# Layer-two mix by 64-column products, and the last batch's stores issued between the loads of tiles 8 to 15

**Profiler page.** One profiled execution on the slowest core, in us unless ns is written; L12 is line 12 of the kernel. 1 busy time (PEld: TensorE's weight loads), 2 busy tenths in 40 slices (PEclk: granted clock), 3 DMA queues, 4 the chain that ended last, 5 costly groups with the idle time before them and its releaser, 6 DMA issues. The chain is left out here.

```text
span 2441.6 us, 99790 instructions
## 1 busy us (share of the span) xinstructions
PE 1904.9 (78%) x37528; PEld 1313.3 (54%) x37528; DVE 1909.5 (78%) x3642; ACT 1619.3 (66%) x3237; POOL 1031.4 (42%) x1021
## 2 busy tenths in 40 slices
PE   0396658888885666778777788657799999999967
PEld 0124447777774435777777777523354544545432
DVE  6799988999996997666756666686588888888875
ACT  0399977888886997777767777546555555555532
POOL 0002027999995102556655556300244344444411
PEclk9998669999997666989989889889999999999988
DMA  2104786555551677434433334120222222222210
GB/s 56 13 5 112 166 186 126 123 124 122 122 123 45 142 170 171 88 78 85 89 73 83 80 77 85 37 83 13 98 79 82 86 77 77 88 80 78 72 55 17
DMA packets 435611, 217.70 MB, mean 89 GB/s; under 512 B 301259, under 2 KB 404843, under 8 KB 435304
## 3 DMA queue, kind: packets, MB, share of 16 engines
q1 hardware_dynamic: 433320, 213.68, 36.7%
q10 hardware_dynamic: 2112, 1.36, 0.4%
HBM read 161.97 MB, written 52.96 MB: 88 GB/s over the span
## 5 line engine op out<-in xcount | busy, mean ns | idle before, releaser
L849 PE MATMUL pQ<-QM,QX 128*128 128x64 f16 (+1 forms) x5760 | 545.6, 218 | 14.4 <-issue 14.4
L847 PE MATMUL pQ<-neigh_lo,QX 128*128 128x32 f16 (+1 forms) x5760 | 534.1, 191 | 16.7 <-issue 16.7
L847 PEld LDWEIGHTS pQ<-neigh_lo,QX 128*128 128x128 f16 x5760 | 505.6, 105 | 21.4 <-issue 18.5
L849 PEld LDWEIGHTS pQ<-QM,QX 128*128 128x128 f16 x5760 | 496.9, 105 | 16.6 <-issue 16.2
L706 POOL TENSOR_TENSOR QT<-small,mx 128x450 f32<-128x450 f32 x384 | 365.4, 952 | 229.7 <-DVE mx L768 228.7
L713 POOL TENSOR_TENSOR QT<-QT,R 128x450 f32<-128x450 f32 x384 | 365.7, 952 | 76.4 <-DVE R L781 66.6
L768 DVE TENSOR_REDUCE mx<-small 128x15 f32<-128x450 f32 x384 | 225.6, 588 | 136.8 <-ACT small L960 136.7
L960 ACT ACTIVATE small<-pQ 128x450 f32<-128x450 f32 x384 | 208.8, 544 | 149.5 <-PE pQ L849 146.3
L966 ACT ACTIVATE onehot<-pQ 128x480 f32<-128x480 f32 (+1 forms) x384 | 295.2, 769 | 4.7 <-PE pH L875 3.0
L1931 POOL TENSOR_TENSOR MT<-cb,decay 128x512 f32 (+1 forms) x128 | 163.5, 1298 | 247.9 <-PEq L1699 150.1
L979 ACT ACTIVATE QT<-QT 128x450 f32<-128x450 f32 x384 | 223.7, 583 | 58.5 <-POOL QT L706 58.2
(11 more groups left out here) (361 smaller groups left out, 3843.3 us busy)
## 6 DMA issues: line engine op xcount, KB each, us to landing
scratch_q<-QT SPq DMA_DIRECT2D x128, 360.0 KB, 5.6
QM<-scratch_q SPq DMA_DIRECT2D x192, 240.0 KB, 2.7
QX<-scratch_q SPq DMA_DIRECT2D x768, 60.0 KB, 2.4
Wg<-in_in_proj SPq DMA_DIRECT2D x64, 256.0 KB, 2.6
Wh<-in_in_proj SPq DMA_DIRECT2D x64, 256.0 KB, 2.8
Wo<-in_out_proj SPq DMA_DIRECT2D x64, 256.0 KB, 2.5
W_s<-in_in_proj SPq DMA_DIRECT2D x16, 256.0 KB, 2.7
CT<-scratch_c SPq DMA_DIRECT2D x192, 11.2 KB, 2.2
```

The source lines that it names most:

```text
L847: nc.tensor.matmul(pQ[:, p, u // PB, o + 32:o + BW], qx[u], W["neigh_lo"][:, 0:O], start=False, stop=True, skip_group_check=True)
L849: last = nc.tensor.matmul(pQ[:, p, u // PB, o:o + BW], qx[u], qm[u], start=False, stop=True, skip_group_check=True)
```

**Timings so far.**

| what | value |
|---|---|
| median of 3 runs | 2451.73 us (2449.13 to 2455.43) |
| profiled execution | 2443.34 us, its span 2441.6 us |
| mean granted TensorE clock | 0.903 |
| busy share PE, DVE, ACT, POOL | 78%, 78%, 66%, 42% |
| instruction queue q8, whole span | 146 packets, 2.39 MB |
| layer one attention (about) | 352 to 745 us, full pace 20 to 21 POOL operations in 20 us |
| layer two attention (about) | 942 to 1558 us, 7 to 17 POOL operations in 20 us |
| SP in layer two | last window store issued up to 955.14 us, first CT load from 955.26 us, first mix at 959.8 us |
| mix products L875, in both layers | 30-column moving operand, two matmul records for each product |

**Reference program.**

```python
def _get_graph_features(feats, inds_list, perm, W_lin, b_lin, k=K):
    B, N, C = feats.shape                       # 16, 512, 32
    ...
    for inds in inds_list:                      # 4 orders
        neigh = gather(feats, inds)
        gf = jnp.concatenate([jnp.broadcast_to(center, (B, N, k, C)), neigh - center], axis=-1)
    ...
    scores = jnp.einsum('bihd,bjhd->bhij', qh, qh) / np.float32(np.sqrt(headdim))
    attn = jax.nn.softmax(scores, axis=-1)
    out = jnp.einsum('bhij,bjhd->bihd', attn, qh).reshape(B * N, k, total)
    fused = out @ W_lin.T + b_lin
    return fused.reshape(B, N, k, 64)
...
g1 = _get_graph_features(f0, inds_list, perm1, W_lin1, b_lin1)
h1 = jnp.einsum('oc,bnkc->bonk', W_conv1, g1)       # 32 channels
h1 = _lrelu(_instance_norm(h1, (2, 3)))
feats1 = h1.max(axis=-1)
g2 = _get_graph_features(feats1.transpose(0, 2, 1), inds_list, perm2, W_lin2, b_lin2)
h2 = jnp.einsum('oc,bnkc->bonk', W_conv2, g2)       # 64 channels
```

**Modification.** In the mix, each slot's strips of 32 columns are joined into one product with all O columns: 64 in layer two. In layer one O is 32, so that its products stay as they were. On SP, the last batch's four window stores are left out of the gather part, and one is issued behind each of the four loads of tiles 8 to 15; the loads of tiles 0 to 7 are spread over two steps of the gather's end; SP's attention steps have 16 tiles written out ahead of the loop in place of 8, and the wait for all stores moves from tile 7 to tile 15. `steps` is called by all engines; for all but SP its new arguments keep the old behaviour.

```diff
-def steps(eng, step, T, U, before_last=None):
+def steps(eng, step, T, U, before_last=None, apart=1):
 
-    for s in list(range(U)):
+    for s in range(apart * U):
         step(s % U, ...)
-    with eng.Fori(1, T // U) as i:
+    with eng.Fori(apart, T // U) as i:
...
-    if before_last:
-        before_last()
     for s in range(T, T + U):
+        if before_last:
+            before_last(s - T)
         step(s % U, ...)
...
-                    for m in range(M):
+                    for m in range(0 if isinstance(b, int) and b == B - 1 else M):
                         store_windows(sp, k3, r, m)
...
-            def first_windows():
+            def first_windows(s):
...
-                for k in range(0, U, 2):
+                for k in (4 * s, 4 * s + 2) if s < 2 else ():
                     load_windows(k, 0)
...
-                if at(0) and not isinstance(at(0)[0], int) and k % 2 == 0:
+                if at(0) and not (isinstance(at(0)[0], int) and at(0)[0] < U) and k % 2 == 0:
                     t, r = at(0)
                     sp.wait_ge(projected, t + 2)
                     load_windows(k, r)
+                    if isinstance(t, int):
+                        sp.wait_ge(q_v, B * QV + 4 * QV)
+                        store_windows(sp, (B - 1) % 4, (B - 1) // 4, k // 2)
...
-                if at(0) and isinstance(at(0)[0], int) and at(0)[0] == U - 1:
+                if at(0) and isinstance(at(0)[0], int) and at(0)[0] == 2 * U - 1:
                     for k in range(4):
                         sp.wait_ge(q_out[k], QO * (B // 4) + QO)
...
-            steps(sp, step, T, U)
+            steps(sp, step, T, U, apart=2)
...
-                    strips = [(slot, half) for slot in range(SL) for half in range(O // 32)]
-                    for slot, half in strips:
-                        at0 = slot * O + 32 * half
-                        out = pH[at0:at0 + 32, p, 0:GC]...
+                    for slot in range(SL):
+                        out = pH[slot * O:slot * O + O, p, 0:GC]...
...
-                        nc.tensor.matmul(out, W["center"][:, 32 * half:32 * half + 32], ctr, start=True, stop=False)
+                        nc.tensor.matmul(out, W["center"][:, 0:O], ctr, start=True, stop=False)
...
                     for u in range(SUBS):
-                        for slot, half in strips:
-                            at0 = slot * O + 32 * half
-                            last = nc.tensor.matmul(pH[at0:at0 + 32, p, 32 * u:32 * u + PTS * K],
-                                                    Vs[:, first + slot, u * O + 32 * half:u * O + 32 * half + 32],
+                        for slot in range(SL):
+                            last = nc.tensor.matmul(pH[slot * O:slot * O + O, p, 32 * u:32 * u + PTS * K],
+                                                    Vs[:, first + slot, u * O:u * O + O],
                                                     AT[:, (first + slot) % NA, 32 * u:32 * u + PTS * K],
                                                     start=False, stop=u == SUBS - 1)
```

More of the change, by code:

```diff
@@ L860, in mix @@
                         pe.wait_ge(c_in[c], (r * (U // RV) + ring) * 16 + 16)
-                    strips = [(slot, half) for slot in range(SL) for half in range(O // 32)]
-                    for slot, half in strips:
-                        at0 = slot * O + 32 * half
-                        out = pH[at0:at0 + 32, p, 0:GC].rearrange("p (s x) -> p s x", x=32)[:, :, 0:PTS * K]\
+                    for slot in range(SL):
+                        out = pH[slot * O:slot * O + O, p, 0:GC].rearrange("p (s x) -> p s x", x=32)[:, :, 0:PTS * K]\
                             .rearrange("p s (n j) -> p s n j", n=PTS)
```

**Predicted.** ScalarE's 4.69 us a pair was taken to bound layer two's attention stage: 96 x 4.7 = 451 us plus some 10 us, against 616, so 155 us less, with nothing for the stores: 2297 us, range 2275 to 2340.

**Effect.** The edit saved 4.6% of the run time.

The changed kernel takes 2339.4 us (median of 4 runs, 2338.0 to 2341.15) where the kernel before takes 2452.86 us on the same chip: ratio 0.9539, 95% interval 0.9522 to 0.9555, or 113 us less. The forecast was 2297 us, with a range of 2275 to 2340.

The account below looks back on a forecast made before the run.

Parts of the forecast that it names:

- the gaps: Layer two's attention stage: TensorE's loop code fetched again in each turn; at 512 matmuls a turn, 165 us of gaps should go.
- ScalarE's 4.69 us: Layer two's attention stage: ScalarE's time from one eviction of pH to the next, claimed to set the pace after the change.
- The overlap that the prediction asked for: Layer two's mix: if the two slots still overlap, it gets no slower than 1.2 us, perhaps half of that.
- the moved stores: Starts of the attention stages: queue freed for first centre loads, perhaps 3 us a layer, mostly given back; counted as nothing.
- The other side: Layer two's mix: 64-column products not overlapping, 40 ns each, pair 5.9 us, gaps left, kernel near 2565 us; slower 0.02.

**Why the prediction was right in its direction and main cause, and 42 us too low.**

**The main cause.** Layer two lost its time around the jump back of TensorE's loop. Before, a turn held 1,520 weight loads and matmuls; the 22 jumps back cost 85.6 us (every second one 7.1 to 7.6 us, the others 0.3 to 0.5 us), and 35.6 us of short waits came within the turns, while the instruction queue moved 97 packets and the granted clock was 0.91 on average (980 to 1540 us). The 64-column products shorten the turn to 1,024. Afterwards, from 980 to 1440 us, there is no wait, no packet of that queue, and a clock of 1.00. With the 64-column mix alone the kernel took 2345.58 us against 2441.83 us, 96 us less. That it is the length of the loop, not the number or form of the products, is shown both ways: the same 64-column products in a loop of 16 tiles a turn instead of eight (2,048 loads and matmuls) took 2395.68 us, with 10 waits for its 10 jumps back and 105 packets; and a loop with three of its four mixes in strips (1,396 a turn) took 2298.63 us, with no wait of TensorE from 980 to 1400 us.

The Trainium skill, "Runtime: NRT & Kernel Launch", section "Instruction fetch mechanics", says that instructions come in blocks of 16 KiB (256 instructions), that TensorE holds 2,048 of them, and that a taken branch to a target outside the current window of two pages forces a fetch before execution can go on. The trace agrees with the block (2.39 MB in 146 packets is 16.4 KB each) and with a stall at the branch. It does not agree with a window of two blocks: turns of 1,024 and of 1,396 weight loads and matmuls, four blocks and more, jumped back without a wait or a packet. Nor are 2,048 instructions a safe length here, as a turn of 1,520, to which some 30 waits and register operations come, was already fetched again.

**Right: the gaps and what they were.** The prediction read the 7.25 us gap with the instruction queue's packets beside it as a refetch, and counted 760 matmuls a turn against 512. It put about 165 us of a 616 us stage down to it. From 980 to 1540 us waits make up 121 us of that. In the same stretch TensorE was busy 438.7 us with 16,460 records, which at the undisturbed pace (190 records in 4.7 us) would take 407 us: 32 us more, beside a granted clock of 0.91 (0.50 from 1224.79 to 1228.20 us, after a long wait). The rest lies at the start and the end of the stage. In one point the reading was off: the prediction had the code fetched again in each turn, but the packets and the long waits come once in two turns.

**Wrong: "the mix itself gets no slower than 1.2 us, and ScalarE's 4.69 us then sets the pace".** It takes 1.81 us, 30 ns a record against 9.6 ns in strips. That makes TensorE the bound: 5.37 us a pair of tiles in place of 4.7, with ScalarE waiting 0.6 us for it in each. The prediction expected 155 us less; 96 pairs x 0.67 = 64 us of it went there. The overlap that the prediction asked for is there: with the products of the pair's two tiles (slots) issued one tile after the other a record took 56 ns and the kernel 2483.26 us. But the step took the time of one group of columns as fixed. Four strips alternated at 9.6 ns, so that, if all four overlap, a group's weight load and pass took 38 ns (one strip group by itself was not run); a group of 64 columns takes 60 ns when two alternate, and 56 ns by itself. Half as many groups overlap, and each is half as long again. The number of records halved, and their spacing tripled.

The Trainium skill, "TensorE: Matmul & The Clock Gate", section "LDWEIGHTS (loading the stationary operand)", gives a load P / 1.2 ns for P columns. As an estimate from it, a load of 64 columns would take 53 ns and one of 32 columns 27 ns, to which the pass of 30 columns comes. The trace agrees with the direction and roughly with the size: 60 and 38 ns a group. The records of the loads themselves overlap one another (7,479 of 114 ns are busy 81.4 us together); from 1000 to 1400 us they last 114 ns on average with 32 columns (kernel before) and 138 ns with 64 (changed kernel):

```profile
L875 PEld LDWEIGHTS pH<-hmax,onehot 128*32 128x32 f32 x7479 | 81.4, 114 | 11.3 <-issue 7.8
```

```profile
L875 PEld LDWEIGHTS pH<-hmax,onehot 128*64 128x64 f32 x4440 | 141.5, 138 | 3.7
```

The cost of this step is measured directly. With one of the four mixes put back in strips the kernel gained again (ratio 0.9498 to the kernel before), with three of four 0.9413, 2298.63 us. The mix products of layer two, 510.0 us from first to last in the changed kernel, took 494.3 and 468.9 us, that is 0.65 and 0.57 us less for each mix put back. In the kernel with three of four, a pair in strips took 4.71 us beside one of 5.36 us in 64-column products.

**Undersized: the moved stores, taken as nothing.** Alone they gained 7 us (2434.58 against 2441.83 us, ratio 0.9968, 0.9958 to 0.9978). Before, the last stores were issued until 955.1 us and held up the centres' load behind them. With them moved alone, layer one's first mix starts at 362.7 instead of 369.1 us and its last at 756.8 instead of 758.5 us, so that most of the 6 us is given back, as the prediction allowed. In layer two the first mix starts at 954.3 instead of 960.1 us and the last at 1563.2 instead of 1571.3 us: there nothing is given back, and that is the term that was put at nothing.

**The sum.** Expected 155 us less; 64 us were lost to the slower mix, and about 7 us came from the stores: 98 us. Layer two's mix products, from first to last, take 101 us less (611.2 and 510.0), the profiled spans differ by 103 us (2441.6 and 2338.6), the medians by 113 us. The kernel before took 2452.86 us beside the changed kernel, but 2443.34 us when it was profiled and 2441.83 and 2443.72 us on the chips of the experiments; why it was some 10 us slower there is open. The measured 2339.4 us lies 0.6 us inside the stated range: that it lies inside is luck, as the largest error, the slower mix, stood in no term of the sum.

**The other side.** The way to a slower kernel that the prediction named, products that do not overlap while the gaps remain, did not occur. Without overlap but also without gaps the kernel took 2483.26 us, slower than the 2441.83 us before: the alternation of the slots is worth more than the whole change.

**What to carry to other kernels.**

Where every engine of a pipelined loop stands still at regular intervals and one starts again "by itself", count the waits against the loop's jumps back and read them one by one (here a total of 85.6 us in 22 hid 11 long ones and 11 of next to nothing), and look whether the instruction queue moves packets in the loop: if so, the length of that engine's turn is the thing to shorten, and only to just below the limit. Before narrow products are joined into wider ones, take the spacing of their records from the trace and the number of column groups that overlap: here 120 records at 9.6 ns were faster than 60 at 30 ns. The best of the kernels tried keeps the strips where the loop has room for them (three mixes of four, 2298.63 us).

**What the runs showed of the hardware that was not expected.**

- The limit for TensorE's loop lies between 1,396 and 1,520 weight loads and matmuls a turn here (some 30 waits, register operations and a branch not counted). Above it the stalls take two forms. With 1,520, every second jump back costs 7.1 to 7.6 us and the others 0.3 to 0.5 us, with 97 packets in 22 turns. With 2,048 (16 tiles), each of the 10 jumps back costs 2.9 to 3.4 us, with 105 packets. For 16 tiles that is 11.0 us of waits (121.2 in 11, the short ones within the turns included) and 8.8 packets against 3.1 us and 10.5 packets. Why the shorter loop, which fetches less, waits longer was not tested.
- Two 64-column groups alternating give 30 ns a record of a 30-column float32 product, one group alone 56 ns, four 32-column groups 9.6 ns.
- A gap costs more than its length: after the idle 7.25 us before 1224.79 in the kernel before, the granted clock was 0.50 (1.2 GHz) until 1228.20 us, and the first mask products took 0.56 us, where they take 0.37 at 1.00.
